# Attention operands assembled by DMA instead of placed by the engines, in a two-layer cross-attention and mixture-of-experts kernel

## The diff under test

The operands of the peaks and scores are now assembled by DMA, for four heads ("quad") each. The rows of one operand of a peak are 32 channels of the query and 77 rows of the mask (`m_top`); the other operand holds the keys of two pairs of heads and ones that pick the mask row of a key (`k_top`), so one matmul gives masked logits. `m_low` and `k_low` hold the low parts and the maxima with their picking ones, so a score chunk of one quad takes two matmuls; the last chunk of each half takes the rest of two quads, with four. The keys go once a layer to DRAM, masked by head parity, and come back in nine transfers a unit; the query is projected once a unit instead of twice and copied by twelve transfers, mask and maxima by one each. The fixed ones are written by GpSimd once for each of two buffers. The `row_valid` step (a query with all keys masked) goes. Keys of a head pair are interleaved, so the maxima are taken over every second column. The casts of the expert weights to high and low parts are now made expert by expert, with a step each in the order (`cast0`, `cast1`); the loads of weights are steps of it too (`load`), and the whole list is new. It starts with the peaks of two batches, and places first-layer attentions of batches 2 and 3 among the second-layer work of batches 0 and 1.

```diff
--- before.py
+++ after.py
...
 ORDER = steps_of("""
...
+peak.a0.0 peak.a0.1 peak.a0.2 const.a0.1 peak.a0.3 peak.a0.4 peak.a0.5 peak.a0.6 load.a0.4 peak.a0.7 peak.a0.8
+peak.a0.9 query.a1.0 peak.a0.10 peak.a0.11 peak.a0.12 peak.a0.13 load.a0.5 peak.a0.14 load.a0.6 peak.a0.15
+setup.a0.JOINED peak_T.a0.0 load.a0.7 load.a0.8 attn_bias.a0.0 peak.a1.0 peak.a1.1 peak.a1.2 peak.a1.3 load.a0.9
+peak.a1.4 peak.a1.5 setup.a0.JOINED_BIAS load.a0.10 cast0.m0.0 cast0.m0.1 peak.a1.6 peak.a1.7 cast0.m0.2
...
+MOVES = {"keys_moved": ("keys", 3 * 3), "q_top_moved": ("query", QUADS), "q_low_moved": ("query", 2 * QUADS),
+         "mask_moved": ("mask_T", 1), "max_moved": ("peak_T", 1)}
...
+        def wait_moved(eng, name, u):
+
+            ring = k_at if name == "keys_moved" else m_at
+            eng.wait_ge(moved[name][ring.slot(u)], 16 * MOVES[name][1] * ring.turn(u))
...
+        def m_free(eng, u):
+
+            last = m_at.before(u)
+            if last:
+                wait(eng, "scores_full", last, 2 * NCH - 1)
+
+        def pairs_of(operand, i, quad):
+            return operand[:, i, quad].rearrange("p (c x) -> p c x", c=2)[:, :, 0:PW]
...
+                elif kind == "mask_T":
+                    i = m_at.slot(u)
+                    wait(sp, "mask_T_free", u, 0)
+                    m_free(sp, u)
+                    sp.dma_start(m_top[QD:TOP, i].bitcast(F32), spread_over(mask_k[:].bitcast(F32), QUADS))\
+                      .then_inc(moved["mask_moved"][i], 16)
+                elif kind == "keys":
+                    i, last = k_at.slot(u), k_at.before(u)
+                    wait(sp, "operand_made", NAMES["a0"], i)
+                    sp.wait_ge(k_stored[u.layer], 16)
+                    if last:
+                        wait(sp, "scores_full", last, 2 * NCH - 1)
+                    n = 2 * HD
+                    for to, row, part in ((k_top, 0, 0), (k_low, 0, 0), (k_low, QD, 1)):
+                        from_k = k_dram[u.layer, :, part, u.b].rearrange("(q c d) k -> c d q k", q=QUADS, c=2)
+                        for c, at, keys in ((0, 0, slice(0, PW)), (1, PB, slice(MAIN, PW)), (1, MAIN + 64, slice(0, MAIN))):
+                            sp.dma_start(to[row + c * n:row + (c + 1) * n, i, :, at:at + keys.stop - keys.start]
+                                         .bitcast(F32), from_k[c, :, :, keys]).then_inc(moved["keys_moved"][i], 16)
+                elif kind == "query":
+                    i = m_at.slot(u)
+                    m_free(sp, u)
+                    wait(sp, "query_hi", u, arg)
+                    for q in range(QUADS):
+                        sp.dma_start(m_top[0:QD, i, q].bitcast(F32), q_hi[q * QD:(q + 1) * QD].bitcast(F32))\
+                          .then_inc(moved["q_top_moved"][i], 16)
+                    for q in range(QUADS):
+                        sp.dma_start(m_low[QD:LOW, i, q].bitcast(F32), q_hi[q * QD:(q + 1) * QD].bitcast(F32))\
+                          .then_inc(moved["q_low_moved"][i], 16)
+                    wait(sp, "query_lo", u, arg)
+                    for q in range(QUADS):
+                        sp.dma_start(m_low[0:QD, i, q].bitcast(F32), q_lo[q * QD:(q + 1) * QD].bitcast(F32))\
+                          .then_inc(moved["q_low_moved"][i], 16)
+                elif kind == "peak_T":
+                    i = m_at.slot(u)
+                    wait(sp, "peak_T_free", u, 0)
+                    sp.dma_start(m_low[LOW:LOWX, i].bitcast(F32), spread_over(m_low[STAGE:STAGE + H, i, 0].bitcast(F32), QUADS))\
+                      .then_inc(moved["max_moved"][i], 16)
...
+            def operand_constants(i):
+
+                g.memset(k_top[:, i].bitcast(F32), 0.0).then_inc(operand_zero, 1)
+                g.memset(k_low[:, i].bitcast(F32), 0.0).then_inc(operand_zero, 1)
+                pool.wait_ge(operand_zero, 2 * i + 2)
+                for at, first, n in ((0, 0, KEYS), (PB, KA, KB), (MAIN + 64, 0, KA)):
+                    own = k_top[:, i, :, at:at + 2 * n].rearrange("p q (k h) -> p q k h", h=2)
+                    g.affine_select(out=own, in_=own.bitcast(F32), compare_op=ALU.not_equal, fill=1.0,
+                                    base=-QD - first, pattern=[[0, QUADS], [-1, n], [0, 2]], channel_multiplier=1)
+                for c in range(2):
+                    own = k_low[:, i, :, c * PB:c * PB + PW].rearrange("p q (k h) -> p q k h", h=2)
+                    ins = g.affine_select(out=own, in_=own.bitcast(F32), compare_op=ALU.not_equal, fill=1.0,
+                                          base=-LOW - 2 * c, pattern=[[-QH, QUADS], [0, KEYS], [-1, 2]],
+                                          channel_multiplier=1)
+                return ins
...
-                elif kind == "keys":
-                    i, last = k_at.slot(u), k_at.before(u)
-                    wait_part(pool, (K1_B if arg else K1_A) if u.layer else (K0_B if arg else K0_A))
-                    pool.wait_ge(const_cast, 2)
-                    if last:
-                        wait(pool, "scores_full", last, 2 * NCH - 1)
-                    for first, n in ((True, KA), (False, KB)):
-                        part = k_lo[:, u.layer, arg, u.b, 0:KA] if first else k_lo[:, u.layer, arg, u.b, KA:KEYS]
-                        ins = g.tensor_tensor(by_head(k_st[:, i, arg, 1], first),
-                                              part.bitcast(F32).unsqueeze(1).broadcast_to([P, HALF, n]),
-                                              own_k[:].unsqueeze(2).broadcast_to([P, HALF, n]), ALU.mult)
-                    ins.then_inc(sems["keys_lo"], 1)
-                elif kind == "query":
-
-                    i, f = q_at.slot(u), full_at.slot((u, arg))
-                    wait(pool, "query_hi", u, arg)
-                    lo = slice(64, P)
-                    g.tensor_tensor(q_st[lo, i, arg], q_full[lo, f], q_st[lo, i, arg].bitcast(F32),
-                                    ALU.subtract).then_inc(sems["query_lo"], 1)
...
                 elif kind == "query":
-                    i, f, last = q_at.slot(u), full_at.slot((u, arg)), q_at.before(u)
-                    wait(act, "query_full", u, arg)
-                    if last:
-                        wait(act, "scores_full", last, 2 * NCH - 1)
-                    s.activation(q_st[:, i, arg], q_full[:, f], ACT.Copy).then_inc(sems["query_hi"], 1)
+                    last = stage_at.before(u)
+                    wait(act, "query_proj", u, arg)
+                    if last:
+                        wait_moved(act, "q_top_moved", last)
+                        wait_moved(act, "q_low_moved", last)
+                    if u.layer:
+                        s.activation(q_hi[:], ps[:, bank_of(kind, u, arg), :], ACT.Identity,
+                                     bias=qk_bias[:, 1, 0:1]).then_inc(sems["query_hi"], 1)
+                    else:
+                        s.activation(q_hi[:], ps[:, bank_of(kind, u, arg), :], ACT.Copy).then_inc(sems["query_hi"], 1)
...
-                elif kind == "keys":
-                    i, last = k_at.slot(u), k_at.before(u)
-                    if last:
-                        wait(dve, "scores_full", last, 2 * NCH - 1)
-                    for first, n in ((True, KA), (False, KB)):
-                        part = k_hi[:, u.layer, arg, u.b, 0:KA] if first else k_hi[:, u.layer, arg, u.b, KA:KEYS]
-                        ins = v.tensor_tensor(by_head(k_st[:, i, arg, 0], first),
-                                              part.bitcast(F32).unsqueeze(1).broadcast_to([P, HALF, n]),
-                                              own_k[:].unsqueeze(2).broadcast_to([P, HALF, n]), ALU.mult)
-                    ins.then_inc(sems["keys_hi"], 1)
                 elif kind == "xhat_T":
                     wait(dve, "xT_hi_ready", u, arg)
                     i = xT_at.slot(u)
                     v.tensor_tensor(xT_lo[:, i], ps[:, bank_of(kind, u, arg), :], xT_hi[:, i].bitcast(F32),
                                     ALU.subtract).then_inc(sems["xT_lo_ready"], 1)
-                elif kind == "row_valid":
-                    last = valid_at.before(u)
-                    wait(dve, "row_valid_full", u, arg)
-                    if last:
-                        wait(dve, "query_full", last, 1)
-                    v.tensor_scalar(valid[:], ps[:, bank_of(kind, u, arg), :], -BIG * (KEYS - 0.5), None,
-                                    ALU.is_gt).then_inc(sems["valid_ready"], 1)
                 elif kind == "query":
-                    f, last = full_at.slot((u, arg)), full_at.before((u, arg))
-                    wait(dve, "query_proj", u, arg)
-                    wait(dve, "valid_ready", u, 0)
-                    if last:
-                        wait(dve, "query_lo", *last)
-                    v.scalar_tensor_tensor(q_full[:, f], ps[:, bank_of(kind, u, arg), :],
-                                           qk_bias[:, u.layer, 0, arg:arg + 1], valid[:], ALU.add,
```

(134 more changed lines are left out.)

411 lines of the change are left out of this document (214 added, 197 removed).

## The program it belongs to

```python
def _L0_xattn_ref(queries, keys, values, mask, Wq, Wk, Wv, Wo, bo):
    q = (queries @ Wq.T).reshape(N, Qlen, HEADS, HEAD_DIM)
    k = (keys @ Wk.T).reshape(N, Klen, HEADS, HEAD_DIM)
    v = (values @ Wv.T).reshape(N, Klen, HEADS, HEAD_DIM)
    energy = jnp.einsum('nqhd,nkhd->nhqk', q, k)
    energy = jnp.where(mask == 0, jnp.float32(-1e+20), energy)
    attention = jax.nn.softmax(energy / jnp.sqrt(jnp.float32(EMBED)), axis=3)
    out = jnp.einsum('nhqk,nkhd->nqhd', attention, v).reshape(N, Qlen, EMBED)
    return out @ Wo.T + bo
...
x = x + _L0_xattn_ref(_layernorm(x, axis=-1), ctx_1024, ctx_1024, mask_Bx1xSxS2_ik1, ...)
x = x + _L0_ffn_ref(_layernorm(x, axis=-1), L0_ffn_gate_w, L0_ffn_w1, L0_ffn_w2)
x = x + _L1_xattn_ref(_layernorm(x, axis=-1), ctx_1024, ctx_1024, mask_BxSxS2_bk1, ...)
x = x + _L1_ffn_ref(_layernorm(x, axis=-1), L1_ffn_router_w, ...)
```

## The kernel as it stood

| | |
|---|---|
| time, median of 3 runs | 429.12 us (427.24 to 429.71) |
| time of the profiled execution | 429.2 us |
| its span | 427.0 us, mean granted clock 0.963 |
| TensorE matmul (PE) busy | 377.5 us, 88% of the span, 2356 instructions |
| TensorE weight load (PEld) busy | 298.7 us, 70% |
| VectorE (DVE) busy | 294.4 us, 69%, 1110 instructions |
| ScalarE (ACT) busy | 226.0 us, 53% |
| GpSimd (POOL) busy | 123.0 us, 29% |
| chain that ended last | PE 66%, DVE 20%, ACT 4%, POOL 4%, issue 4%, DMA 1% |

### One profiled run, no edit

One profiled execution on the slowest core, in us unless ns is written; L12 is line 12 of the kernel. 1 busy time (PEld: TensorE's weight loads), 2 busy tenths in 40 slices (PEclk: granted clock), 3 DMA queues, 4 the chain that ended last, 5 costly groups with the idle time before them and its releaser, 6 DMA issues.

```text
span 427.0 us, 7263 instructions
## 1 busy us (share of the span) xinstructions
PE 377.5 (88%) x2356; PEld 298.7 (70%) x2356; DVE 294.4 (69%) x1110; ACT 226.0 (53%) x427; POOL 123.0 (29%) x152
## 2 busy tenths in 40 slices
...
GB/s 116 166 270 2 0 2 1 2 1 2 0 2 2 1 0 2 0 2 0 3 2 25 0 2 0 26 2 1 2 0 2 1 2 0 2 0 1 2 2 49
DMA packets 19503, 7.38 MB, mean 17 GB/s; under 512 B 10937, under 2 KB 18955, under 8 KB 19467
## 3 DMA queue, kind: packets, MB, share of 16 engines
...
...
## 4 chain that ended last, share of the span: by engine, by line
PE 66%; DVE 20%; ACT 4%; POOL 4%; issue 4%; DMA 1%; POOLq 0%; ACTq 0%; DVEq 0%
PE ps L1358 13%; PE ps L1174 6%; PE ps L1176 5%; PE ps L1175 5%; PE ps L1170 5%; DVE neg_max L1061 4%; PE ps L1311 4%; PE ps L1384 4%; PE ps L1322 4%; PE ps L1320 3%; PE ps L1307 3%; PE ps L1308 3%; PE ps L1291 3%; PE ps L1293 3%; DVE k_st L1017 2%
## 5 line engine op out<-in xcount | busy, mean ns | idle before, releaser
L782 ACT ACTIVATE hid_T<-ps 128x512 f32<-128x512 f32 x64 | 36.4, 597 | 51.2 <-PE ps L1176 26.6
L631 POOL TENSOR_TENSOR rstd<-var_e,neg_half 128x4 f32<-128x4 f32 x16 | 16.2, 1013 | 156.7 <-DVE var_e L991 156.7
L1358 PE MATMUL ps<-dn,hid_T 128*128 128x128 f32 x512 | 60.3, 275 | 0.4 <-ACT hid_T L782 0.4
L1358 PEld LDWEIGHTS ps<-dn,hid_T 128*128 128x128 f32 x512 | 59.5, 192 | 1.4 <-issue 0.6
L1102 DVE SCALAR_TENSOR_TENSOR x<-ps,comb,x 128x128 f32<-128x128 f32 x128 | 36.1, 344 | 31.2 <-PE ps L1358 30.7
L1061 DVE TENSOR_REDUCE neg_max<-ps 128x4 f32<-128x308 f32 x128 | 50.9, 470 | 8.3 <-PE ps L1293 7.9
L759 ACT ACTIVATE prob<-ps 128x512 f32<-128x512 f32 x80 | 45.5, 594 | 18.3 <-PE ps L1311 8.3
L1291 PE MATMUL ps<-k_st,q_st 128*128 128x308 f32 x128 | 45.2, 450 | 10.4 <-POOL q_st L661 6.1
L1293 PE MATMUL ps<-mask_q,ident_b 128*128 128x308 bf16 x128 | 41.8, 339 | 0.0
L661 POOL TENSOR_TENSOR q_st<-q_full,q_st 64x512 fp32r<-64x512 f32 x16 | 21.1, 1321 | 58.1 <-ACT q_st L747 57.7
L1291 PEld LDWEIGHTS ps<-k_st,q_st 128*128 128x128 f32 x128 | 29.1, 227 | 12.4 <-issue 7.3
...
## 6 DMA issues: line engine op xcount, KB each, us to landing
...
```

The costliest lines, as they stand in the source:

```text
L782: s.activation(hid_T[:, hid_at.slot((u, e)), half], ps[:, bank_of(kind, u, arg), :], ACT.Silu).then_inc(sems["silu_done"], 1)
L1358: ins = m(ps[:, to, t * P:(t + 1) * P], hid_T[:, h, half, t * P:(t + 1) * P], dn0[:, arg, half], start=(half == 0), stop=(half == 1))
```

## Measured

New time over old: 1.0333, so slower.

The changed kernel takes 443.19 us (median of 4 runs, 441.88 to 445.01) against 429.41 for the kernel before beside it: a ratio of 1.0333, 95% interval 1.028 to 1.0387. It is slower by 3.3%; 387 us was forecast.

What follows compares the result with a forecast made beforehand. TensorE was taken to bound the kernel, busy 377.5 of 427.0 us: 37 us less work gives about 340, 390 with the earlier idle time, and 387 after exposed transfers (6) and better overlap (9). Range 369 to 412 us.

Steps and rivals of the forecast that it cites:

- What leaves TensorE, 37 us: On TensorE: 128 mask matmuls 18.6 us, score matmuls 11.0, second query projection and row checks 7.4; work falls to about 340.
- VectorE loses 18 us and the maxima stay at 0.39 us each: On VectorE: at least 12.7 us of key placing and about half of 11.6 us of query work go; maxima 0.39 each.
- I let exposed transfers (some 6 us) and better overlap (some 9 us) nearly cancel: Between query, peaks, maxima and scores: two added transfers per batch-layer against overlap from the new order, taking 390 to 387 us.
- The idle time of before was carried over (49.5 us): On TensorE: the earlier kernel's idle time was added to about 340 us of work, giving 390.
- Keys and constants before the first peak: At the start: keys and constants have to be in place before the first peak; no size was given.
- The new order hides transfers: In the step order: other units' work goes between, and peaks mix with feed-forward matmuls, hiding the maxima's 0.39 us.
- The strongest way to a slower kernel, transfers uncovered, 460 us: Operand transfers stay uncovered: 16 times 4.4 us on top of 390, about 460 us; chance of slower 0.12.

## Afterwards

### Why the prediction was wrong

**The main cause: SyncE's single queue issues the operand transfers one at a time and in order, mostly 0.4 to 0.6 us each, and queries and maxima wait in it.** Twelve query, nine key, one mask and one maxima transfer of each of eight attentions took 113 us of that queue, and in four attentions the finished maxima lay 3.6 to 13.7 us behind other issues. With the same bytes moved by three query and three key transfers, and the maxima issued by ScalarE, SyncE needed 41 us for operands and the kernel took 412.8 us instead of 443.2. With the eight maxima transfers alone moved to ScalarE's queue it took 426.4 us, with three query transfers instead of twelve alone 427.4 (in the runs with fewer transfers some heads get wrong data of the same size).

On queues the Trainium skill ("DMA: Bandwidth & Descriptors", section "Issuing engines are not separate DMA queues") says that issuing from several engines only saves the time that the sequencer takes to start a transfer, "which is usually small relative to the DMA itself". Here it was not small: a query transfer took 0.59 us of issue beside 2.0 us to landing. And moving the eight maxima transfers saved 17 us, where their own issues took 5.2 us together: most of what was saved is their wait behind the issues of others.

Point by point:

- *What leaves TensorE, 37 us at the price of back-to-back starts.* The prices held: a peak costs 0.145 us and a score matmul 0.23 at the upper clock level. The sum held nearly, once the queue was short: from the first expert matmul on, where about six of the eight attentions lie, the kernel with three query and three key transfers and the maxima on ScalarE's queue needs 323.8 us against 348.5 before, 25 us less, and TensorE is busy 23 us less, where three quarters of 37 are 28. The changed kernel did not get it: TensorE's busy time there fell by 13 us to 364.4, not to 340. In that same part it was busy 308.1 us at a mean clock of 0.90, where the kernel with the short queue needs 295.2 us at 0.95 for the same 1888 matmuls.
- *VectorE loses 18 us and the maxima stay at 0.39 us each.* The forecast said "at least" for most of it, and it was more: VectorE's busy time fell by 26 us. The reduction over every second column takes 469 ns as against 470, as taken.
- *The step that failed: "I let exposed transfers (some 6 us) and better overlap (some 9 us) nearly cancel".* A transfer was priced by its time to landing alone, and two were counted for each attention. The time that the issuing engine spends on each was left out, as was its place in one queue, and there are 23 for each attention, not two. TensorE waited 20.0 us for maxima and 13.9 for queries directly, its idle time rose from 49.5 to 78.8 us, and its mean granted clock fell from 0.963 to 0.888: behind one wait of 4.21 us, 24 score matmuls took 10.6 us, 0.43 each instead of 0.23.
- *The idle time of before was carried over (49.5 us).* It did not hold with the long queue, but does nearly without it: with the fewer transfers, fewer constants for the second buffer and the 1 MB weight load put behind the second query, TensorE idles 403.0 − 351.5 = 51.5 us, at a clock of 0.935.
- *Keys and constants before the first peak: named, not priced.* They are a second, smaller cause that the queue hides. Four of five GpSimd selects of the second buffer left out and the 1 MB weight load put behind the second query gained nothing in the changed kernel (444.4 us), since the maxima behind the second query's issues left no earlier, but 8 us with the short queue (412.8 to 404.7). TensorE's waits for queries fell with it from 14.3 to 1.4 us. How much each of the two gave was not run apart.
- *The new order hides transfers.* One run bears it out: the change with the steps in the order of before took 488.2 us, 45 more. It was not enough.
- *The strongest way to a slower kernel, transfers uncovered, 460 us.* The direction was right, the price was put on flight. Flight is not the main cause: with three query transfers instead of twelve the bytes stayed and the maxima took 4.3 us to land instead of 3.0, yet the kernel won 16 us; with the fewer key transfers and the maxima on ScalarE's queue as well it won 30, and SyncE's issues fell from 10% of the chain to 1% while landing stayed at 6%.

What stays open: the 18 us between 404.7 and the forecast 387 were not split further; its clock (0.935) and the first 79 us, no shorter than before although their work fell, are where they show. What the clock alone cost was not measured apart from the gaps, nor a version with fewer transfers and all heads right.
